# Sliding and causal attention: the sums of probabilities and values move 65 and 17 columns instead of 128

## The chip, the cores and the metric

The kernel runs on 1 core of a Trainium2 chip. Times are device microseconds (us) of one execution of the whole program. Engines are named as in the profile: PE is TensorE's matmuls, PEld its weight loads, DVE is VectorE, ACT is ScalarE, POOL is GpSimd, SP is SyncE.

## The reference, cut to what matters

A decoder of two layers runs over 8 sequences of 128 positions with 256 features, in f32. Layer 0 is sliding-window attention (32 query heads, 8 key and value heads of 64 features), cross-attention with an adapter (32 heads of 8 features) and a mixture of 16 experts. Layer 1 is causal attention (16 heads of 16 features), a quantised cross-attention and a gated feed-forward block. A residual and a layer norm follow each part. The change touches the last product before the output projection in the two attentions:

```python
# layer 0, sliding attention (masks: causal, and at most 64 positions back)
probs = jax.nn.softmax(scores, axis=-1)
attn = jnp.einsum('bhqk,bhkd->bhqd', probs, v_rep)
...
# layer 1, causal attention
attn = jax.nn.softmax(scores, axis=-1)
out = jnp.einsum('bnqk,bnkd->bnqd', attn, v)
```

## The kernel before, in words

One tile is one sequence: 128 positions on 128 partitions. There are 8 tiles, and a program in a fixed order, written out by hand, for each engine; engines wait for each other on semaphores that count finished work.

Probabilities are computed without their division by the row's sum. Each head's values carry one column of ones behind them, so that the sum of probabilities and values gives the head's output and the row's sum at once: 64 + 1 = 65 columns in the sliding attention, 8 + 1 = 9 in the cross-attention, 16 + 1 = 17 in the causal one. VectorE then takes the reciprocal of the last column and multiplies (L1338 and L1339 for the sliding heads). A group is four heads (GH); TensorE turns the four probability tiles of a group (L1890, transposes), ScalarE copies them to probsT (L887), and TensorE multiplies them with the values: the turned probabilities are the weights (128x128, f32), the values are what moves.

In the sliding sums (head_sums, kind "a", L1955) and the causal sums (group_sum, L1940) the moving operand is not a head's 65 or 17 columns but WIDE = 128 columns that begin at that head: they run on into the next heads' values. What the further columns give is not read. In the sliding attention each head has 128 columns of a PSUM bank of its own; in the causal one the heads stand 17 columns apart and each head's matmul overwrites what its predecessor wrote beyond its own 17. The value buffers (v_all, and v_wide of each lane) are longer by what the last head runs over. The cross-attention's sums (L1959) have it the other way round: the values with 9 columns are the weights, and the probabilities move.

Layer 0 goes tile by tile. A heads phase (heads_phase(b)) of tile b takes the cross-attention of tile b (kind "x", 16 groups) and, for b below 7, mixes in the sliding attention of tile b + 1 (kind "a", 8 groups) in an order written out in MIXED; these are the seven mixed blocks. Beside the experts (beside_experts(b)) the projections and transposes of the next tiles are laid between the experts' matmuls. The sliding attention of tile 0 runs in an opening of its own (opening). dense(bank, count) issues matmuls of the identity that nobody reads. In the sliding sums, group g waits until VectorE has read the group before it.

Layer 1's causal stage runs in steps, one tile entering per step; in a step TensorE works on three or four tiles: projections of one, scores and sums of the next (each in two halves of two groups, causal_scores and causal_sums), output and query projection of the one before. After it come the quantised cross-attention (scores L2385, sums L2399) and the feed-forward block.

Every f32 matmul of the program stands in the trace as two records, each with a weight load of its own.

Of the kernel before, what the change touches and what calls it, by code (L numbers as in the profile page):

```python
# [26 lines left out]
P = 128  # L27
# [3 lines left out]
H0, KV0, HD0 = 32, 8, 64  # L31
HX, HDX = 32, 8
H1, HD1 = 16, 16
# [7 lines left out]
GH = 4  # L41
# [8 lines left out]
XB = 3  # L50
FBS = [2, 2, 1, 1]
FB0 = [sum(FBS[:j]) for j in range(len(FBS))]
WIDE = 128
GX = HX // GH
G1 = H1 // GH

# [188 lines left out]
def head0(g, i):  # L245
    return 8 * (g // 2) + g % 2 + 2 * i


def headx(g, i):
    return 4 * (4 * (g // 4) + i) + g % 4  # L250


def head1(g, i):
    return 4 * i + g
# [55 lines left out]
def decoder(nc, a, mid, keys_dram, values_dram, out, debug=6):  # L310
    ctx = ExitStack()
    with ctx:
        def sb(name, shape, dt=F32):
            return ctx.enter_context(nc.sbuf_tensor(name, shape, dt))
# [125 lines left out]


        nv0, nvx = KV0 * (HD0 + 1), HX * (HDX + 1)
        v_all = sb("v_all", [P, nv0 + 2 * nvx + WIDE])
        v0_wide, vx_wide, avx_wide = v_all[:, 0:], v_all[:, nv0:], v_all[:, nv0 + nvx:]
        v0 = v0_wide[:, 0:KV0 * (HD0 + 1)].rearrange("p (h d) -> p h d", h=KV0)
        probs = sb("probs", [P, 4, 512])
        probsT = sb("probsT", [P, 2, 512])
        row_max = sb("row_max", [P, 4, GH])
# [10 lines left out]
        qk_pad = big[:, 0:2 * HX * PAD].rearrange("p (h d) -> p h d", d=PAD)  # L459
        qkT = bigT[:, 0:16, :]  # L460
        ak_pad = kdup[:].rearrange("p a b c -> p (a b c)").rearrange("p (h d) -> p h d", d=PAD)
        vx, avx = (w[:, 0:HX * (HDX + 1)].rearrange("p (h d) -> p h d", h=HX) for w in (vx_wide, avx_wide))

        o0T = [bigT[:, 8:12, :], bigT[:, 12:16, :], bigT[:, 16:20, :], bigT[:, 0:4, :]]
        att = sb("att", [P, D])
# [14 lines left out]
        ps_o = ps("ps_o", [P, 2, 512])  # L480
# [13 lines left out]
        def sliding_bank(t, g):  # L494

            return ps_o[:, 1 if t else g % 2, :]
# [73 lines left out]
        L0, L1 = Layer(sem, "0", T0, P0), Layer(sem, "1", T1, P1)  # L570
# [29 lines left out]
        scaled_scales = sem("scaled_scales")  # L600


        nv1 = H1 * (HD1 + 1) + WIDE - HD1 - 1

        def pads(ap):
            return ap.rearrange("p (h d) -> p h d", d=PAD)
# [7 lines left out]
        def region(t):  # L614
# [26 lines left out]
        N4, N5, N6 = (Norms(sem, f"_{n}", *zip(*((r, rest.take(6), rest.take(2), rest.take(1)) for r in pair)))  # L641
                      for n, pair in ((4, (res[:], dups.take(D))), (5, (xa[:], dups.take(D))),
                                      (6, (free.take(D), free.take(D)))))
        assert nv1 >= (H1 - 1) * (HD1 + 1) + WIDE
        for used in (rest, freed, outs, keys, dups, free, *homes):
            assert used.at <= used.ap.shape[-1]

# [3 lines left out]
        def lane_of(t):  # L651
            return lanes[t % LANES]
# [1209 lines left out]
        def _(pe):  # L1862
# [30 lines left out]
            def taken(L, key):  # L1893
                pe.wait_ge(L.trans_taken, L.t.done(0, key))

            def dense(bank, count):

                for _ in range(count):
                    nc.tensor.matmul(bank.rearrange("p (a b) -> p a b", a=4), ident_b[:],
                                     ident_b[:].unsqueeze(1).broadcast_to([P, 4, P]), start=True, stop=True)  # L1900
# [36 lines left out]
            def group_sum(L, b, g, dst, v):  # L1937
                pe.wait_ge(L.trans_taken, L.t.done(0, ("p", g)))
                for i in range(GH):
                    ins = nc.tensor.matmul(dst(i), probsT[:, g % 2, i * P:(i + 1) * P], v(i), start=True, stop=True)  # L1940
                ins.then_inc(L.summed, 1)

            def head_sums(group):
                kind, t, g = group
                at = G0.at[group]
                if kind == "a":
                    if t or g >= 2:
                        pe.wait_ge(out0_ready, t * KV0 + (g if t else g - 1))
                elif g % 4 == 0 and t * 4 + g // 4:
                    pe.wait_ge(oT_ready, t * 4 + g // 4)  # L1950
                taken(L0, ("p", *group))
                for i in range(GH):
                    turned_probs = probsT[:, at % 2, i * P:(i + 1) * P]
                    if kind == "a":
                        ins = nc.tensor.matmul(sliding_bank(t, g)[:, i * WIDE:(i + 1) * WIDE], turned_probs,  # L1955
                                               wide(v0_wide, head0(g, i) // 4, HD0 + 1), start=True, stop=True)
                    else:

                        ins = nc.tensor.matmul(ps_o[PAD * i:PAD * i + HDX + 1, 0, g % 4 * P:(g % 4 + 1) * P],  # L1959
                                               (vx if g < GX else avx)[:, headx(g % GX, i), :], turned_probs,  # L1960
                                               start=True, stop=True)
                ins.then_inc(L0.summed, 1)

            def wide(ap, n, w):

                return ap[:, n * w:n * w + WIDE]

            def x_transpose(key, x):
                transpose(L0, key, lambda k: x[:, k * P:(k + 1) * P], KD,
# [189 lines left out]
            def opening():  # L2159
                pe.wait_ge(ld_w["k0"], 16)  # L2160
                project_in(0, "k")
                pe.wait_ge(ld_w["q0"], 16)
                project_in(0, "q0")
                pe.wait_ge(ld_w["v0"], 16)
                project_in(0, "v")
                pe.wait_ge(ld_w["q123"], 16)
                project_in(0, "q1")
                k0_transposes(0)
                q0_transposes(0, 0)
                pe.wait_ge(ld_ctx, 16)  # L2170
                pe.wait_ge(ld_w["ctx0"], 16 * 2)
                project(L0, ("ck", 0), ctxT, w_x, D, D)

                pe.wait_ge(dve_done, 1)
                taken(L0, ("q0", 0, 0))
                pair_scores(("a", 0, 0))
                project(L0, ("cv", 0), ctxT, w_x, 2 * D, D)
                project_in(0, "q2")
                ak_transposes(0)
                project_in(0, "q3")  # L2180
                q0_transposes(0, 1)
                probs_transposes(0)
                taken(L0, ("q0", 0, 1))
                pair_scores(("a", 0, 2))
                probs_transposes(1)
                pair_sums(0)
                project_in(1, "k")
                q0_transposes(0, 2)
                probs_transposes(2)
                taken(L0, ("q0", 0, 2))  # L2190
                pair_scores(("a", 0, 4))
                probs_transposes(3)
                pair_sums(1)
                o0_turn(0, 0)
                project_in(1, "q0")
                q0_transposes(0, 3)
                probs_transposes(4)
                taken(L0, ("q0", 0, 3))
                pair_scores(("a", 0, 6))
                probs_transposes(5)  # L2200
                pair_sums(2)
                o0_turn(0, 1)
                project_in(1, "q1")
                pe.wait_ge(ld_kv2, 16 * 2)
                project(L0, ("k2", 0), ctxT, w_kv2, 0, D)
                probs_transposes(6)
                probs_transposes(7)
                pair_sums(3)
                o0_turn(0, 2)
                out0(0, range(0, 12))  # L2210
                o0_turn(0, 3)
                project(L0, ("v2", 0), ctxT, w_kv2, D, D)
                out0(0, range(12, 16))
                k0_transposes(1)
                project_in(1, "q2")
                q0_transposes(1, 0)
                x_transpose(("x1", 0), xa)
                q0_transposes(1, 1)
                pe.wait_ge(ld_w["att0"], 16 * 2)
                project_qkx(0)  # L2220
                project_in(1, "q3")
                project(L0, ("vx", 0), xT[1], w_x, 2 * D, D)
                for j in range(4):
                    qk_transposes(0, j)
                project_in(1, "v")
                q0_transposes(1, 2)
                c_transposes(0)
                q0_transposes(1, 3)
# [37 lines left out]
                    turn("p", G, lambda n: probs[:, G % 4, n * P:(n + 1) * P], GH)  # L2266

            def causal_sums(s, pair):
                w = HD1 + 1
                for G in (G1 * s + 2 * pair, G1 * s + 2 * pair + 1):  # L2270
                    group_sum(L1, 0, G, lambda n: wide(ps_o[:, s % 2, :], GH * (G % G1) + n, w),
                              lambda n: wide(lane_of(s).v_wide, head1(G % G1, n), w))

            for i in range(STEPS_A):
                p, s, q, r = at_a(i)
# [93 lines left out]
            for u in range(HEADS + SUM_LAG):  # L2369
                if u < HEADS:  # L2370
                    t, h = u // H1, u % H1
# [11 lines left out]
                    for n in range(2):  # L2383
                        r = slice(STK * n, STK * n + 3 * HD1)
                        ins = nc.tensor.matmul(psum[:, n, :], (own if h % 2 == n else other)[r, h // 2, :],  # L2385
                                               keys2T[r, h % 2, :, h // 2, :], start=True, stop=True)
                    ins.then_inc(s2, 1)
                if u >= SUM_LAG:
                    v = u - SUM_LAG
                    t, h = v // H1, v % H1  # L2390
# [7 lines left out]
                    for n in range(TILES):  # L2398
                        ins = nc.tensor.matmul(ps_p[:, av % 2, h * HD1:(h + 1) * HD1],  # L2399
                                               n2T[:, v % TURNS, n * P:(n + 1) * P].bitcast(FP16),  # L2400
                                               vals2[:, n, h * HD1:(h + 1) * HD1].bitcast(FP16), start=(n == 0),
                                               stop=(n == TILES - 1))

                    ins.then_inc(out2 if h < H1 - 1 else L1.proj, 1)
                t, h = u // H1, u % H1
# [122 lines left out]
```

## Time and profile before

| | |
|---|---|
| runs | 1417.89 us median of 3 (1417.55 to 1419.35) |
| profiled execution | 1417.26 us, of it 1415.5 us of span |
| mean granted TensorE clock | 0.907 |
| instructions | 24455 |

The span runs from the first to the last instruction. A granted clock of 1.00 is 2.4 GHz, one of 0.50 is 1.2 GHz; a mean between them is a stretch with some time at either level. Durations of matmuls in the trace are latencies, from start to result; matmuls are pipelined, so that the time which one of a series costs is read from the distance of starts.

### The profile page before, as it was taken

The numbers are of one execution on the slowest core, as the hardware profiler recorded it, in microseconds if no ns is written. First come the engines' busy times: TensorE is split into PE (matmuls) and PEld (weight loads), VectorE is DVE, ScalarE is ACT, GpSimd is POOL, SyncE is SP. The second block draws the span as 40 slices with busy tenths as digits, with TensorE's granted clock in tenths as the row PEclk, the third lists the DMA queues.
The fourth block names the chain that finished last, engine by engine and source line by source line (L and its number), as shares of the span: only waits on it lengthen the run. The fifth ranks groups of instructions, "written<-read, shape, count | busy, mean of one in ns | idle before, by whom it ended". The sixth has DMA issues, their size and how long they took to land.

```text
span 1415.5 us, 24455 instructions
## 1 busy us (share of the span) xinstructions
PE 1237.8 (87%) x9108; PEld 850.1 (60%) x9113; DVE 1046.5 (74%) x2349; ACT 675.3 (48%) x1286; POOL 135.1 (10%) x223
## 2 busy tenths in 40 slices
PE   6979999999999999999899999989899746677686
PEld 3747666766766766766676676656777623333344
DVE  6778578588677767858857775744888788889877
ACT  2336435434533633643553363442444358878751
POOL 2210010010011001002001100000000011111101
PEclk9989999999999999999999999999999955555588
DMA  7331002000100200200010013000300179989910
GB/s 240 154 105 63 12 12 66 13 1 16 63 12 16 62 12 12 66 12 5 26 49 12 12 63 120 20 23 24 78 8 9 31 124 167 173 151 181 166 23 30
DMA packets 176117, 86.06 MB, mean 61 GB/s; under 512 B 138240, under 2 KB 170368, under 8 KB 175744
## 3 DMA queue, kind: packets, MB, share of 16 engines
q1 hardware_dynamic: 174848, 84.13, 25.3%
q8 instruction: 74, 1.21, 0.4%
q10 hardware_dynamic: 1152, 0.36, 0.1%
q14 instruction: 43, 0.35, 0.1%
HBM read 43.57 MB, written 5.24 MB: 34 GB/s over the span
## 4 chain that ended last, share of the span: by engine, by line
PE 63%; DVE 19%; ACT 6%; issue 6%; DMA 5%; POOL 1%; SPq 0%; DVEq 0%; POOLq 0%; ACTq 0%
PE ps_t L1890 12%; PE ps_p L1874 11%; PE ps_s L2123 8%; PE ps_o L2040 5%; DMA w_moe<-w_moe 4%; PE ps_o L2030 4%; PE ps_o L1955 4%; PE ps_o L2123 3%; PE ps_p L1932 3%; DVE probs L1275 2%; ACT w_moe L1116 2%; PE ps_s L1932 2%; PE ps_o L1959 2%; DVE w_moe L1778 2%; DVE row_max L1281 1%
## 5 line engine op out<-in xcount | busy, mean ns | idle before, releaser
L1890 PE MATMUL ps_t<-ident,probs 128*128 128x128 f32 x1072 | 170.3, 280 | 28.5 <-ACT probs L1065 8.0
L925 ACT ACTIVATE probs<-probs 128x512 f32<-128x512 f32 x184 | 115.6, 628 | 136.6 <-DVE probs L1275 136.6
L1890 PEld LDWEIGHTS ps_t<-ident,probs 128*128 128x128 f32 x1072 | 123.2, 142 | 78.1 <-issue 37.9
L887 ACT ACTIVATE probsT<-ps_t 128x512 f32<-128x512 f32 x232 | 136.5, 589 | 64.0 <-PE ps_t L1890 63.8
L2123 PE MATMUL ps_s<-w_moe,xbT 128*128 128x352 f32 x352 | 122.1, 471 | 0.0
L1874 PE MATMUL ps_p<-w_qkv,xinT 128*128 128x512 f32 (+1 forms) x240 | 104.8, 560 | 11.4 <-DMA xinT<-in_xT 7.6
L2399 PEld LDWEIGHTS ps_p<-vals,w_moe 128*128 128x128 f16 x1024 | 37.2, 105 | 97.7 <-DMA w_moe<-w_moe 76.4
L831 POOL TENSOR_TENSOR rms<-mean_sq,neg_half 128x8 f32<-128x8 f32 x40 | 67.1, 1679 | 267.3 <-DVE mean_sq L1309 267.3
L887 ACT ACTIVATE bigT<-ps_t 128x512 f32<-128x512 f32 (+1 forms) x128 | 69.0, 553 | 33.3 <-PE ps_t L1890 31.4
L2399 PE MATMUL ps_p<-vals,w_moe 128*128 128x16 f16 x1024 | 48.2, 176 | 38.6 <-DMA w_moe<-w_moe 37.9
L2123 PEld LDWEIGHTS ps_s<-w_moe,xbT 128*128 128x128 f32 x352 | 64.0, 194 | 22.1 <-issue 1.5
L1955 PE MATMUL ps_o<-v_all,probsT 128*128 128x128 f32 x512 | 70.6, 282 | 6.6 <-DVE big L1339 6.2
L823 POOL TENSOR_TENSOR rstd<-mean_var,neg_half 128x1 f32<-128x1 f32 x24 | 15.7, 655 | 626.9 <-DVE mean_var L1233 626.9
L2040 PE MATMUL ps_o<-w_moe,bigT 128*128 128x256 f32 x288 | 70.8, 382 | 5.1 <-ACT bigT L887 5.1
L991 ACT ACTIVATE vals<-ps_s 128x176 f32<-128x176 f32 x88 | 27.9, 317 | 96.5 <-PE ps_s L2123 96.5
L1874 PEld LDWEIGHTS ps_p<-w_qkv,xinT 128*128 128x128 f32 x240 | 44.4, 192 | 47.8 <-issue 33.4
L1955 PEld LDWEIGHTS ps_o<-v_all,probsT 128*128 128x128 f32 x512 | 62.4, 192 | 12.7 <-DVE big L1339 11.2
L2040 PEld LDWEIGHTS ps_o<-w_moe,bigT 128*128 128x128 f32 x288 | 53.6, 190 | 20.8 <-ACT bigT L887 7.0
L1275 DVE TENSOR_TENSOR probs<-ps_p,row_max 128x512 f32<-128x512 f32 x88 | 60.2, 684 | 5.4 <-PE ps_s L1932 1.9
L1266 DVE TENSOR_TENSOR probs<-ps_s,mask_in 128x512 f32<-128x512 f32 x60 | 40.9, 681 | 27.5 <-PE ps_s L1932 27.5
L1116 ACT ACTIVATE w_moe<-ps_s,w_moe 128x1024 int16<-128x1024 f32 x43 | 51.7, 1203 | 19.7 <-POOL w_moe L862 19.2
L1778 DVE TENSOR_REDUCE w_moe<-ps_s 128x1 f32<-128x1024 f32 x43 | 52.5, 1220 | 10.9 <-PE ps_s L2385 10.2
(342 smaller groups left out, 2736.5 us busy)
## 6 DMA issues: line engine op xcount, KB each, us to landing
w_out<-in_wT_out SPq DMA_DIRECT2D x8, 2048.0 KB, 8.4
w_moe<-in_wT_gu SPq DMA_DIRECT2D x1, 5632.0 KB, 17.6
w_moe<-in_wT_down SPq DMA_DIRECT2D x1, 2816.0 KB, 10.2
keys<-keys2T SPq DMA_DIRECT2D x8, 256.0 KB, 2.0
keys2T<-keys SPq DMA_DIRECT2D x4, 512.0 KB, 10.4
w_moe<-w_moe SPq DMA_TRANSPOSE x128, 3.3
w_qkv<-in_wT_qkv SPq DMA_DIRECT2D x3, 512.0 KB, 4.9
w_qkv<-in_wT_qkv SPq DMA_DIRECT2D x1, 1536.0 KB, 8.3
```

What stands on the lines that cost most here:

```text
L887: nc.scalar.activation(dst, src.bitcast(BF16) if dst.dtype == BF16 else src, ACT.Copy)\
L925: nc.scalar.activation(probs[:, at % 4, :], probs[:, at % 4, :], ACT.Exp).then_inc(L0.exped, 1)
L1116: nc.scalar.activation(n2[:, u % TURNS], flat(shared_scores(u)[:]), ACT.Exp, scale=q2s[:, 0, h:h + 1], bias=lane_of(t).max2[:, 1, h:h + 1] ...
L1275: nc.vector.tensor_tensor(q, q if is_masked(ahead) else scores_of(last), row_max[:, last % 4, :].unsqueeze(2).broadcast_to([P, GH, P]), AL ...
L1778: nc.vector.tensor_reduce(max2[:, 0, h:h + 1], flat(shared_scores(u)[:]), X, ALU.max).then_inc(maxed2, 1)
L1874: ins = nc.tensor.matmul(ps_p[:, n % 2, 0:width], xTi[:, k, :], w[:, k, col:col + width], start=(k == 0), stop=(k == last - 1))
L1890: ins = nc.tensor.transpose(dst[:, i * P:(i + 1) * P], src(i), ident_b[:] if bf else ident[:])
L1932: ins = nc.tensor.matmul(score_bank(at + j)[:, i * P:(i + 1) * P], q, k, start=kind == "x", stop=kind == "x" or i == GH - 1)
L1955: ins = nc.tensor.matmul(sliding_bank(t, g)[:, i * WIDE:(i + 1) * WIDE], turned_probs, wide(v0_wide, head0(g, i) // 4, HD0 + 1), start=Tru ...
L2040: ins = nc.tensor.matmul(ps_d[:, 0:D], hT_block(k), w_down[:, k, :], start=(k == 0), stop=(k == FB - 1))
L2123: ins = nc.tensor.matmul(ps_e[e % XB][:, 0:2 * F], xT[2][:, k, :], w_gu[:, k, 2 * F * e:2 * F * (e + 1)], start=(k == 0), stop=(k == KD - 1))
L2399: ins = nc.tensor.matmul(ps_p[:, av % 2, h * HD1:(h + 1) * HD1], n2T[:, v % TURNS, n * P:(n + 1) * P].bitcast(FP16), vals2[:, n, h * HD1:( ...
```

## The change

The moving operand becomes a head's own columns: 65 in the sliding sums, 17 in the causal ones. WIDE and the buffers' extra columns go. In the sliding attention a head's result still begins at a multiple of 128 columns of its bank, and the columns behind its 65 are no longer written. In the opening one dense matmul over all 512 columns of ps_o's first bank is added, ahead of the first scores.

```diff
-WIDE = 128
...
-        v_all = sb("v_all", [P, nv0 + 2 * nvx + WIDE])
-        v0_wide, vx_wide, avx_wide = v_all[:, 0:], v_all[:, nv0:], v_all[:, nv0 + nvx:]
-        v0 = v0_wide[:, 0:KV0 * (HD0 + 1)].rearrange("p (h d) -> p h d", h=KV0)
+        v_all = sb("v_all", [P, nv0 + 2 * nvx])
+        v0 = v_all[:, 0:KV0 * (HD0 + 1)].rearrange("p (h d) -> p h d", h=KV0)
...
-        nv1 = H1 * (HD1 + 1) + WIDE - HD1 - 1
+        nv1 = H1 * (HD1 + 1)
...
-                        ins = nc.tensor.matmul(sliding_bank(t, g)[:, i * WIDE:(i + 1) * WIDE], turned_probs,
-                                               wide(v0_wide, head0(g, i) // 4, HD0 + 1), start=True, stop=True)
+                        ins = nc.tensor.matmul(sliding_bank(t, g)[:, i * P:i * P + HD0 + 1], turned_probs,
+                                               v0[:, head0(g, i) // 4, :], start=True, stop=True)
...
                 pe.wait_ge(dve_done, 1)
+
+                dense(ps_o[:, 0, :], 1)
                 taken(L0, ("q0", 0, 0))
                 pair_scores(("a", 0, 0))
...
-                w = HD1 + 1
+                sums = ps_o[:, s % 2, 0:H1 * (HD1 + 1)].rearrange("p (h d) -> p h d", h=H1)
                 for G in (G1 * s + 2 * pair, G1 * s + 2 * pair + 1):
-                    group_sum(L1, 0, G, lambda n: wide(ps_o[:, s % 2, :], GH * (G % G1) + n, w),
-                              lambda n: wide(lane_of(s).v_wide, head1(G % G1, n), w))
+                    group_sum(L1, 0, G, lambda n: sums[:, GH * (G % G1) + n, :],
+                              lambda n: lane_of(s).v[:, head1(G % G1, n), :])
```

## Rows read from the trace of the kernel before

**Rows 1.** The page: busy time by engine, and slices of the granted clock

```profile
PE 1237.8 (87%) x9108; PEld 850.1 (60%) x9113; DVE 1046.5 (74%) x2349; ACT 675.3 (48%) x1286; POOL 135.1 (10%) x223
...
PEclk9989999999999999999999999999999955555588
```

**Rows 2.** The chain that ended last: the page, and its pieces, 1060 to 1090 us

```profile
PE 63%; DVE 19%; ACT 6%; issue 6%; DMA 5%; POOL 1%; SPq 0%; DVEq 0%; POOLq 0%; ACTq 0%
PE ps_t L1890 12%; PE ps_p L1874 11%; PE ps_s L2123 8%; PE ps_o L2040 5%; DMA w_moe<-w_moe 4%; PE ps_o L2030 4%; PE ps_o L1955 4%; PE ps_o L2123 3%; PE ps_p L1932 3%; DVE probs L1275 2%; ACT w_moe L1116 2%; PE ps_s L1932 2%; PE ps_o L1959 2%; DVE w_moe L1778 2%; DVE row_max L1281 1%
...
1065.94 1.98 PE ps_o L1940 x16
```

**Rows 3.** Groups by shape: xcount | busy us, mean ns | idle us before, releasers

```profile
L1955 PE MATMUL ps_o<-v_all,probsT 128*128 128x128 f32 x512 | 70.6, 282 | 6.6 <-DVE big L1339 6.2 <-ACT probsT L887 0.4
...
L1955 PEld LDWEIGHTS ps_o<-v_all,probsT 128*128 128x128 f32 x512 | 62.4, 192 | 12.7 <-DVE big L1339 11.2 <-issue 0.6
...
L1940 PE MATMUL ps_o<-w_moe,probsT 128*128 128x128 f32 x256 | 32.0, 278 | 0.0
...
L1874 PE MATMUL ps_p<-w_router,xbT 128*128 128x16 f32 x32 | 4.9, 268 | 3.8 <-ACT xbT L887 3.8
...
L1899 PE MATMUL ps_t<-ident_b 128*128 128x512 bf16 x60 | 16.9, 394 | 0.0
...
L2399 PE MATMUL ps_p<-vals,w_moe 128*128 128x16 f16 x1024 | 48.2, 176 | 38.6 <-DMA w_moe<-w_moe 37.9
```

**Rows 4.** TensorE's timeline (start, us): one causal half, and the first router projection

```profile
1064.78 1.16 PE L2258 MATMUL ps_s<-bigT 16*128 16x128 f32 x16
1065.87 2.05 PE L1940 MATMUL ps_o<-w_moe,probsT 128*128 128x128 f32 x16
1067.76 1.03 PE L1874 MATMUL ps_p<-w_qkv,w_outx 128*128 128x256 f32 x4
...
160.50 0.62 PE L1874 MATMUL ps_p<-w_router,xbT 128*128 128x16 f32 x4 [0.47 <-ACT xbT L887]
160.96 0.54 PE L2123 MATMUL ps_s<-w_moe,xbT 128*128 128x352 f32 x1
```

**Rows 5.** Windows: length, busy us of PE, PEld, DVE, ACT, POOL; clock, DMA share, GB/s

```profile
160.50:278.04 117.54, 111.63 (x801) 80.37 (x801) 85.66 (x212) 53.19 (x107) 10.27 (x8) 0.99 0.09 27
278.04:394.32 116.28, 110.29 (x801) 79.72 (x801) 85.68 (x212) 53.07 (x107) 10.26 (x8) 1.00 0.09 28
215.50:218.90 3.40, 2.32 (x31) 1.53 (x29) 3.32 (x10) 1.71 (x4) 0.95 (x1) 1.00 0.09 34
218.90:222.40 3.50, 3.31 (x22) 1.76 (x24) 3.50 (x6) 2.15 (x5) 0.00 (x0) 0.51 0.01 4
799.20:802.60 3.40, 2.70 (x36) 1.92 (x32) 3.29 (x10) 1.20 (x4) 0.95 (x1) 1.00 0.02 5
802.60:809.40 6.80, 6.25 (x45) 4.28 (x38) 4.11 (x7) 3.14 (x6) 0.00 (x0) 0.50 0.05 19
985.00:1126.90 141.90, 124.89 (x977) 100.95 (x976) 116.96 (x283) 58.04 (x107) 4.44 (x8) 1.00 0.16 37
1126.90:1352.20 225.30, 150.38 (x1362) 67.78 (x1364) 186.76 (x248) 166.56 (x281) 39.48 (x136) 0.50 0.90 155
1057.09:1074.65 17.56, 15.98 (x129) 13.03 (x127) 14.97 (x39) 7.61 (x14) 0.55 (x1) 1.00 0.03 9
```

**Rows 6.** Opening: memset and the first mask's load (start, us); the memsets of L1727

```profile
0.76 1.12 POOL L818 MEMSET v_all<- 128x1224 f32 x1
...
23.08 0.13 PEld L1919 LDWEIGHTS ps_s<-mask_window,ident_b 128*128 128x128 bf16 x2 [0.28 <-issue]
...
L1727 DVE MEMSET w_moe<- x2: 378/378/378, 987.1 to 1000.5; 128x383 f32 x2
```

**Rows 7.** TensorE's timeline, 215 to 219 us

```profile
215.69 1.16 PE L1932 MATMUL ps_s<-bigT 8*128 8x128 f32 x16
...
218.11 0.41 PE L1959 MATMUL ps_o<-probsT,v_all 128*9 128x128 f32 x8
```

More of the change, by code:

```diff
@@ L461, in decoder @@
         ak_pad = kdup[:].rearrange("p a b c -> p (a b c)").rearrange("p (h d) -> p h d", d=PAD)
-        vx, avx = (w[:, 0:HX * (HDX + 1)].rearrange("p (h d) -> p h d", h=HX) for w in (vx_wide, avx_wide))
+        vx, avx = (v_all[:, nv0 + i * nvx:nv0 + (i + 1) * nvx].rearrange("p (h d) -> p h d", h=HX) for i in range(2))
         o0T = [bigT[:, 8:12, :], bigT[:, 12:16, :], bigT[:, 16:20, :], bigT[:, 0:4, :]]
@@ L643, in decoder @@
                                       (6, (free.take(D), free.take(D)))))
-        assert nv1 >= (H1 - 1) * (HD1 + 1) + WIDE
         for used in (rest, freed, outs, keys, dups, free, *homes):
@@ L1962, in head_sums @@
                 ins.then_inc(L0.summed, 1)
-            def wide(ap, n, w):
-                return ap[:, n * w:n * w + WIDE]
             def x_transpose(key, x):
```

## The prediction, made before the result

> **What bounds the kernel now.** I read five views, in this order. The page's busy times and its slices [rows 1] show TensorE busy in 87% of the span, and the granted clock: close to full nearly everywhere, and near half from slice 33 to slice 38. The chain of work [rows 2] gives TensorE 63% of the span, so whatever lengthens its work lengthens the kernel. The changed lines differ there: the sliding sums (L1955) are 4% of the whole chain, and of the causal sums (L1940), which run in two pieces of 16 passes per tile, one piece of 1.98 us per tile lies on the chain. The instruction groups [rows 3] show what a pass costs: each f32 matmul of the program is two records, a weight load and a pass for each half; there are 512 sliding and 256 causal records. Durations are latencies (275 to 282 ns), and the pitch has to be read from starts: in the timeline [rows 4] 16 causal passes begin at 1065.87 and the next group at 1067.76, so a pass costs 1.89 / 16 = 0.118 us. The windows [rows 5] give the clock by stretch: 1.00 over the causal stage (985 to 1126.9 us), 0.50 over the 225 us behind it.
>
> **The narrower sums themselves.** Removed are 63 of 128 moving columns in 512 passes and 111 of 128 in 256 passes. Does a pass get cheaper? Both keep f32 weights of 128 columns, and the weight loads stand one per pass, busy 62.4 of the 70.6 us of the sliding sums [rows 3]. The nearest row without wide moving data is the router's projection: 128x128 f32 weights, 16 moving columns [rows 3]. Its four passes begin at 160.50 and the next line's at 160.96 [rows 4]: 0.46 / 4 = 0.115 us. So with 16 columns a pass costs 0.115 us and with 128 it costs 0.118: the loads set the pace in both. 65 lies between 16 and 128, so both changed lines save between 0 and 0.003 us per pass: at most 512 x 0.003 = 1.5 us and 256 x 0.003 = 0.8 us. I take half for what is off the chain and for the column counts: -1 us (bounds 0 and -2.3). The result of a group comes some 10 ns earlier (268 against 278 ns), which is inside that.
>
> The Trainium skill, page "TensorE: Matmul & The Clock Gate", section "Back-to-back issue gap", gives a formula by which a matmul taken by itself is spaced by its moving columns, and it says that in a stream of load and matmul pairs both operations set the spacing. By the formula alone the passes would shrink almost with their columns, as the second rival prices it; by the router's row nothing is gained. I follow the row.
>
> **Memory and memsets.** v_all loses 128 of 1224 columns and each lane's values 111 of 383. The memset of v_all ends at 0.76 + 1.12 = 1.88 us; what waits for it, by way of VectorE, are the first scores, which begin with the mask at 23.08 [rows 6]: 0. The two lane memsets on VectorE take 378 ns each [rows 6]; by columns each loses 0.11 us, at most -0.2 in all on the chain: 0. Later tiles of SBUF move down; no row prices that, and nothing in these rows hangs on an address: 0.
>
> **The added matmul.** dense(ps_o, 1) puts one bf16 128x512 matmul into the opening, ahead of the wait for the first turned queries. Nothing is queued in front of it but the projection of ck; behind it stand the mask matmuls and scores of the first two groups. Its price is 16.9 / 60 = 0.28 us by the same helper's row [rows 3], at most its latency 0.39. Its cover: TensorE's load of the mask starts at 23.08 after 0.28 us of idling, waiting for the first turned queries [rows 6]. So 0 to +0.39; I take +0.1, most of it being covered.
>
> **The granted clock.** This is the term that decides. The clock has two levels in the rows, 1.00 (2.4 GHz) and 0.50 (1.2 GHz). What TensorE does before it falls is not always idling. From 215.5 to 218.9 us it is busy 2.32 of 3.40 us, and then the clock is at half until 222.4; from 799.2 to 802.6 it is busy 2.70 of 3.40, and the clock is at half until 809.4 [rows 5]. What ran there are x-head scores with 8 rows of weights and sums with 9 output columns, between transposes [rows 7]: instructions that keep the engine occupied and use little of the array. The long stretch at half is of the same kind: TensorE is busy 150.38 of 225.30 us [rows 5], and its commonest matmul moves 16 columns [rows 3]. The same work can also hold full clock: the block from 278.04 to 394.32 has the same heads phase, and its clock is 1.00 throughout [rows 5]. So thin work makes a fall possible, and where it lies decides.
>
> The change makes thin work out of full work. Of a causal tile's step (17.56 us, [rows 5]) the scores and sums of a half stand back to back: 1.16 us of scores with 16 rows, then 1.89 us of sums, until now full and then moving 17 columns [rows 4]. That happens twice per tile, 16 places. In the heads phases of the seven mixed blocks the sliding sums, until now the fullest work between x-head scores and 9-column sums, halve their columns in 56 groups.
>
> Price of one fall: the block from one router projection, at 160.50 [rows 4], to the next takes 117.54 us with the fall at 218.9, and the following block 116.28 without one [rows 5]: +1.26 us for 3.4 us at half clock. (All that could be lost in 3.4 us is 1.7.) The two falls in heads phases lasted 3.4 and 6.8 us, on average 1.5 times the first: 1.9 us each. Count: I take one of two causal places, 8, and about one per mixed block, 8 in all. Bounds: none, and all 16 causal places with two per block, 32. So +16 x 1.9 = +30.4 us, between 0 and +61.
>
> **Sum.** On the profiled execution's own 1417.26 us (span 1415.5 and 1.8 around it): -1.0 + 0.1 + 30.4 = 1446.8. The median of the runs, 1417.89, stands 0.6 above that execution, so the forecast for a median is 1447.4; I round to **1448 us**.
>
> **Rivals.** (1) *The clock holds.* For it: TensorE's occupation in the block of 278.04 to 394.32 is 110.29 of 116.28 us [rows 5], and the loads keep going at the same pitch whatever moves. Against it: the two falls that followed busy stretches. Time: 1417.9 - 0.9 = 1417. The Trainium skill, the same page, section "Why this matters for your kernels", advises to leave no idle gaps between bursts so that the clock isn't lost; by that rule this change, which opens no gap, costs nothing. The trace does not wholly agree: the fall at 802.6 followed a stretch with 2.70 of 3.40 us busy [rows 5].
>
> (2) *The other side: a pass costs what it moves.* If passes shrank with their columns, the sliding sums' 4% of the chain (56.6 us) would lose 63/128, 27.9 us, and the causal pieces on the chain, 8 x 1.98 = 15.8 us, would lose 111/128, 13.7 us: 1417.9 - 41.6 = 1376. It decides as soon as a pass goes below some 0.10 us. Against it: the router's 0.115 us with 16 columns, and the loads beside the passes.
>
> (3) *The causal stage falls and stays at half.* A step has TensorE busy 15.98 of 17.56 us [rows 5]; at half clock that is at most 32 us, +14.4 per step, for 8 steps +115: 1533. Against it: both falls of the heads phases were over within 6.8 us [rows 5], and a causal step holds transposes and projections of full width besides its thin pieces.
>
> **How the numbers follow.** Falls as priced: 0.75. Clock holds: 0.14. Cheaper passes: 0.07. Half clock throughout: 0.04. The likeliest case by itself runs from 8 falls of 1.26 us (+10, 1427) to the upper bound (+61, 1479). The range takes in the held clock and the upper bound: 1416 to 1480, which leaves out rivals 2 and 3 and a tail of 0.05, 0.16 in all. Slower by over 0.2% (2.8 us, about what a measurement of this kernel can tell from no change): 0.75 + 0.04 = 0.79 less 0.01 for very few falls, 0.78. The held clock is within 0.2% in 0.12 and faster in 0.02; with rival 2 faster has 0.09, and 0.01 more for smaller gains: 0.10.
>
> **What would show it.** Right: in the profile after, the changed lines keep a pitch of 0.11 to 0.12 us per pass and a latency near 265 to 270 ns; the mean granted clock falls from 0.907 to about 0.88 (16 falls of 5.1 us, 82 us more at half); new stretches at 0.50 stand in the heads phases and between 985 and 1127 us; blocks between router projections grow by about 2 us and causal steps by about 2. Wrong: blocks at 116.2 us and steps at 17.56 with a clock of 1.00 (rival 1); passes below 0.10 us (rival 2); steps of 30 us (rival 3). The count of falls is the weakest number: if thin work, once at half clock, keeps it there longer than the two falls of before did, the time goes above 1480.

## The result, and the profile after

The changed kernel is slower: 1436.56 us median of 4 runs (1433.13 to 1442.31) against 1417.75 of the kernel before on the same chip, a ratio of 1.0137 with a 95% interval of 1.0119 to 1.0155. The forecast was 1448 us in a range of 1416 to 1480. The profiled execution took 1442.31 us, the slowest of the four, 1440.5 of it span; its mean granted clock is 0.879, 0.907 before. Of the runs below, one of eight of `slide_only` (1456.94 us) and one of four of `causal_fill` (1462.50) were slow, over 1.5% above the fastest of the same kernel; they count in the medians and not in the ratios.

The page's slices of the granted clock and its busy times, after; to be read against [rows 1]:

```profile
PE 1271.9 (88%) x9114; PEld 874.9 (61%) x9114; DVE 1047.4 (73%) x2349; ACT 677.5 (47%) x1286; POOL 135.0 (9%) x223
...
PEclk9989999999899999999899899999888955555588
```

VectorE, ScalarE and GpSimd have the same work as before. TensorE is busy 34 us longer, although its matmuls move less, and single digits of 8 have appeared where there were nines.

Groups by shape, after, the lines that answer to [rows 3] (the sliding sums are now L1952, the causal ones L1937), and a causal half from TensorE's timeline, to be read against [rows 4]:

```profile
L1952 PE MATMUL ps_o<-v_all,probsT 128*128 128x65 f32 x512 | 68.9, 279 | 6.5 <-DVE big L1336 6.1 <-ACT probsT L884 0.4
...
L1937 PE MATMUL ps_o<-w_moe,probsT 128*128 128x17 f32 x256 | 31.1, 264 | 0.0
...
1087.09 1.16 PE L2253 MATMUL ps_s<-bigT 16*128 16x128 f32 x16
1088.18 1.96 PE L1937 MATMUL ps_o<-w_moe,probsT 128*128 128x17 f32 x16
1089.99 1.43 PE L1871 MATMUL ps_p<-w_qkv,w_outx 128*128 128x256 f32 x4
1091.21 0.63 PE L1887 MATMUL ps_t<-ident,w_moe 128*128 128x128 f32 x2
```

Sixteen causal passes take 1.81 us from start to start, 0.113 us each: seven times fewer columns, and 4% less time. Right behind them the projection of four 256-column passes takes 1.43 us, and 1.03 before [rows 4]. The windows (length, busy us of PE, PEld, DVE, ACT, POOL, clock, DMA share, GB/s) show where the 25.0 us between the two profiled spans lie:

```profile
0.00:163.13 163.13, 136.12 (x961) 95.11 (x961) 109.24 (x246) 65.27 (x117) 20.30 (x18) 0.94 0.35 122
163.13:1004.92 841.79, 797.84 (x5535) 570.72 (x5536) 585.42 (x1463) 366.21 (x744) 64.95 (x53) 0.97 0.09 30
1004.92:1152.10 147.18, 137.75 (x958) 112.14 (x958) 114.48 (x272) 57.41 (x105) 3.84 (x7) 0.86 0.14 33
1152.10:1440.50 288.40, 200.23 (x1660) 96.90 (x1660) 238.26 (x369) 188.62 (x320) 45.87 (x145) 0.59 0.70 125
...
163.13:279.01 115.88, 109.88 (x800) 79.52 (x800) 85.64 (x212) 53.17 (x107) 10.27 (x8) 1.00 0.09 28
279.01:400.61 121.60, 115.85 (x800) 84.39 (x801) 85.72 (x212) 53.37 (x107) 10.26 (x8) 0.94 0.08 26
400.61:517.85 117.24, 111.30 (x800) 80.25 (x800) 85.68 (x212) 53.20 (x107) 10.25 (x8) 0.99 0.09 27
...
1077.00:1080.40 3.40, 3.40 (x35) 2.79 (x35) 3.13 (x13) 0.60 (x1) 0.00 (x0) 1.00 0.00 0
1080.40:1083.80 3.40, 3.06 (x16) 2.52 (x15) 3.04 (x6) 2.04 (x4) 0.00 (x0) 0.50 0.00 0
```

The same four stretches of the kernel before (their ends are the first router projection, the first causal mask and the begin of the long stretch at half clock):

```profile
0.00:160.50 160.50, 133.45 (x961) 93.89 (x961) 109.25 (x246) 64.50 (x117) 20.41 (x18) 0.96 0.36 124
160.50:989.50 829.00, 784.58 (x5536) 561.40 (x5536) 585.31 (x1463) 365.03 (x744) 64.95 (x53) 0.99 0.10 31
989.50:1126.90 137.40, 121.38 (x958) 98.36 (x958) 114.93 (x277) 56.96 (x105) 3.84 (x7) 1.00 0.16 35
1126.90:1415.50 288.60, 198.42 (x1655) 96.42 (x1660) 236.98 (x365) 188.75 (x320) 45.90 (x145) 0.59 0.71 125
```

The opening costs 2.6 us more, layer 0's blocks 12.8, the causal stage 9.8, and what follows -0.2. Every stretch that grew has a lower clock, and the one block between router projections whose clock stayed at 1.00 did not grow (115.88 us; 116.28 before [rows 5]). The last two rows of after show one fall (the begin of a stretch at half clock): from 1077.0 to 1080.4 TensorE is occupied for the whole 3.40 us, and then the clock is at half. Its timeline there has the second sums, the next step's scores and, at half clock, a projection of 1.84 us:

```profile
1076.81 1.86 PE L1937 MATMUL ps_o<-w_moe,probsT 128*128 128x17 f32 x16
1078.52 0.59 PE L2246 MATMUL ps_s<-mask_causal,ident_b 128*128 128x512 bf16 x2
1079.04 1.16 PE L2253 MATMUL ps_s<-bigT 16*128 16x128 f32 x16
...
1082.28 1.84 PE L1871 MATMUL ps_p<-w_qkv,w_outx 128*128 128x256 f32 x4
```

Counted from the trace's record of the granted clock, before and after:

```
stretches at half clock (us at half)   before      after
opening, to the first router           2 (13.7)    4 (20.5)
layer 0's blocks, to the causal stage  4 (17.1)   12 (54.6)
causal stage                           0          10 (41.0)
whole span, us at half                  265         350
```

### The profile page after: what moved, and what is told of

It is laid out like the page before. It is cut to its first block, busy times and chain, and to the rows that moved or that the text cites. A ratio compares the mean times of both kernels' runs of the same rounds, so it can differ in the third digit from the quotient of the medians.

```text
span 1440.5 us, 24461 instructions
## 1 busy us (share of the span) xinstructions
PE 1271.9 (88%) x9114; PEld 874.9 (61%) x9114; DVE 1047.4 (73%) x2349; ACT 677.5 (47%) x1286; POOL 135.0 (9%) x223
## 4 chain that ended last, share of the span: by engine, by line
PE 66%; DVE 18%; issue 5%; ACT 5%; DMA 5%; POOL 1%; SPq 0%; DVEq 0%; POOLq 0%; ACTq 0%
PE ps_t L1887 14%; PE ps_p L1871 12%; PE ps_s L2116 7%; PE ps_o L2033 4%; DMA w_moe<-w_moe 4%; PE ps_o L2023 4%; PE ps_o L1952 3%; PE ps_o L2116 3%; PE ps_p L1929 3%; DVE w_moe L1775 3%; PE ps_s L1929 3%; PE ps_o L1956 3%; DVE probs L1272 2%; DVE row_max L1278 1%; ACT w_moe L1113 1%
## 5 line engine op out<-in xcount | busy, mean ns | idle before, releaser
L1887 PE MATMUL ps_t<-ident,probs 128*128 128x128 f32 x1072 | 180.9, 294 | 22.2 <-ACT probs L922 7.5
L1887 PEld LDWEIGHTS ps_t<-ident,probs 128*128 128x128 f32 x1072 | 133.0, 151 | 72.2 <-issue 40.8
L1871 PE MATMUL ps_p<-w_qkv,xinT 128*128 128x512 f32 (+1 forms) x240 | 108.5, 577 | 11.6 <-DMA xinT<-in_xT 7.8
L1952 PE MATMUL ps_o<-v_all,probsT 128*128 128x65 f32 x512 | 68.9, 279 | 6.5 <-DVE big L1336 6.1
L1952 PEld LDWEIGHTS ps_o<-v_all,probsT 128*128 128x128 f32 x512 | 64.2, 197 | 12.5 <-DVE big L1336 11.1
L1887 PE MATMUL ps_t<-ident,big 128*128 128x128 f32 x400 | 61.6, 285 | 1.0 <-DVE big L1321 0.5
```

Of the source, the lines that this page charges most:

```text
L1871: ins = nc.tensor.matmul(ps_p[:, n % 2, 0:width], xTi[:, k, :], w[:, k, col:col + width], start=(k == 0), stop=(k == last - 1))
L1887: ins = nc.tensor.transpose(dst[:, i * P:(i + 1) * P], src(i), ident_b[:] if bf else ident[:])
L1952: ins = nc.tensor.matmul(sliding_bank(t, g)[:, i * P:i * P + HD0 + 1], turned_probs, v0[:, head0(g, i) // 4, :], start=True, stop=True)
```

## Experiments

Ratios are to the kernel before, on the chip and in the job of that run. Theory: narrower sums make thin stretches, in which TensorE is occupied and the array little used, and behind them the clock falls. Rivals: where the smaller buffers lie; the added matmul; a cost of the sums themselves.

**The two halves alone.** `slide_only` narrows the sliding sums of the kernel before, `causal_only` its causal sums; buffers stay as they were.

```diff
 # slide_only: the sliding sums and the opening's dense matmul as changed; causal_sums as before
 # causal_only: causal_sums as changed; the sliding sums as before, no dense matmul
```

> The kernel before with the sliding sums alone at 65 columns (and the opening's dense matmul); the causal sums keep 128, and all buffers their size and place. Theory (the clock falls where the array is used thinly): the sliding part's share of the loss, which in the changed kernel's profile is 2.6 us in the opening and 12.8 us between the first router projection and the causal stage: a median of 1428 to 1435 us; new stretches at half clock in the heads phases, causal steps at 17.6 us with a clock of 1.00. Rival (the loss comes from where the smaller buffers lie): nothing is moved here, 1417 to 1419 us. Rival (a longer wait somewhere behind the narrower sums, without the clock): blocks longer at a clock of 1.00.

> The kernel before with the causal sums alone at 17 columns; sliding sums at 128, all buffers as before. Theory (the clock): the causal share, 9.8 us in the changed kernel's profile: a median of 1425 to 1430 us, heads-phase blocks at 116.2 us, causal steps at 18.5 to 19.5 us with some seven or eight stretches at half clock between 985 and 1140 us. Rival (placement): 1417 to 1419 us.

`slide_only` took 1423.97 us, 1.0076 (1.0049 to 1.0102); `causal_only` 1424.64 us, 1.0059 (1.0039 to 1.0079). The two add up to 1.35%, the changed kernel's 1.37%. Each shows its falls where its sums were narrowed. Windows of the causal stage and of one step in `slide_only`, then in `causal_only` the blocks up to the first fall of before in block 6, and two steps:

```profile
1005.57:1149.40 143.83, 123.78 (x974) 99.93 (x974) 118.26 (x289) 58.44 (x107) 4.40 (x8) 1.00 0.15 34
1038.03:1055.59 17.56, 15.98 (x129) 13.03 (x126) 14.98 (x39) 7.62 (x14) 0.55 (x1) 1.00 0.03 8
```

```profile
163.00:745.00 582.00, 552.09 (x4000) 398.94 (x3999) 427.93 (x1053) 265.78 (x533) 51.34 (x40) 1.00 0.09 28
...
1059.34:1076.89 17.55, 15.89 (x128) 12.96 (x128) 14.96 (x39) 7.62 (x14) 0.55 (x1) 1.00 0.03 9
1076.89:1095.57 18.68, 17.29 (x129) 14.37 (x128) 15.13 (x39) 7.62 (x14) 0.55 (x1) 0.91 0.03 8
```

A step with 17 columns and no fall takes 17.55 us, as with 128 columns [rows 5]; the next, with one fall, 18.68. So the narrower causal sums cost nothing by themselves, and a fall costs 1.13 us there. `slide_only` came out 4 us below its expectation at the median; its profiled execution, 1432.68 us, lies at the upper end of the runs in its ratio; that of `causal_only`, 1420.61, is the fastest of its five. So the two profiles show where the falls are, and the runs how much they cost.

**Placement.** `room_kept` has the narrow sums in the buffers of before.

```diff
 WIDE = 128
 v_all = sb("v_all", [P, nv0 + 2 * nvx + WIDE])
 nv1 = H1 * (HD1 + 1) + WIDE - HD1 - 1
 # and both sums, and the dense matmul, as changed
```

> The changed kernel's sums (65 and 17 columns, and the dense matmul) in the buffers of the kernel before: v_all and the lanes' values keep their 128 and 111 spare columns, so that every buffer lies where it lay before. Theory (the clock): the same time as the changed kernel, 1432 to 1442 us, clock 0.88. Rival (placement of the buffers): back at 1417 to 1419 us.

1431.51 us, 1.0116 (1.0094 to 1.0138), clock 0.886, 11 falls in layer 0's blocks and 7 in the causal stage. The loss stays with the buffers back in their places; the intervals of this and of the changed kernel overlap, so placement has no part that these runs can tell.

**The added matmul.** `open_dense` is the kernel before with that one line.

```diff
+                dense(ps_o[:, 0, :], 1)
                 taken(L0, ("q0", 0, 0))
```

> The kernel before with nothing but the added dense matmul in the opening. Theory (the sums' width alone decides, by the clock): within 0.2% of before, at most +0.4 us for the matmul. Rival (the gain of the run with 96 columns came from this matmul, not from the width): some 5 us faster than before, as that run was.

1418.01 us, 0.9997 (0.9984 to 1.0009): no difference that these runs can tell.

**Other widths.** `cols112`, `cols96` and `cols80` move that many columns in both sums; each head's place in its bank stays a multiple of 128 in the sliding attention.

```diff
-WIDE = 128
+WIDE = 96    # or 80, 112
-sliding_bank(t, g)[:, i * WIDE:(i + 1) * WIDE]
+sliding_bank(t, g)[:, i * P:i * P + WIDE]
+                dense(ps_o[:, 0, :], 1)    # in the opening, as changed
```

> Both sums move 96 columns. Theory (the clock): a pass still costs 0.112 us, since its weight load sets the pace, and the sums use three quarters of what they used: fewer falls than with 65 and 17, a median between both kernels, 1419 to 1430 us. Rival (a pass costs what it moves): a quarter of the passes' time less, some 10 us on the chain: 1405 to 1410 us.

> Both sums move 80 columns. Theory (narrower sums bring falls; passes are bound by their loads): falls reappear, between the runs with 96 and with 65 and 17 columns: 1412 to 1424 us where before stands at 1416 to 1418. Rival (96 columns were faster because a pass is cheaper the less it moves, and the falls belong to 17 columns alone): still faster than with 96, 1406 to 1410 us.

> Both sums move 112 columns. If the gain at 96 columns is the pitch of a pass (0.19 us per block of 64 sliding passes) together with falls that don't come, and the pitch is set by the weight load from some width below 128 on: as fast as with 96, 1409 to 1413 us, blocks at 116.1 us. If it grows evenly with the width: half of the gain, 1413 to 1416 us.

All three are faster than before: 112 columns 1411.12 us, 0.9953 (0.9938 to 0.9968); 96 columns 1410.76, 0.9965 (0.9952 to 0.9978); 80 columns 1412.4, 0.9961 (0.9946 to 0.9977), with the widest spread of the three (1405.81 to 1416.88). I had expected 96 columns to lie between both kernels, which was wrong; 112 came out as its expectation had it, and 80 at the lower end of what the theory had given. With 80 columns one fall stands in a later block (at 685.0 us) and one in the causal stage (at 1108.2); 65 and 17 columns had 11 to 13 in layer 0's blocks and 7 to 10 in the causal stage, in the profiles of the changed kernel, `room_kept` and the two halves. Where the gain lies is seen in blocks. One without a fall and block 6, for 112 columns and for 96; of 80 columns one without and one with a fall:

```profile
279.37:395.57 116.20, 110.20 (x800) 79.64 (x800) 85.71 (x212) 53.10 (x107) 10.27 (x8) 1.00 0.09 28
744.08:860.25 116.17, 110.17 (x800) 79.64 (x800) 85.65 (x212) 53.22 (x107) 10.27 (x8) 1.00 0.13 42
```

```profile
279.26:395.34 116.08, 110.09 (x801) 79.67 (x801) 85.66 (x212) 53.07 (x107) 10.26 (x8) 1.00 0.09 28
743.52:859.58 116.06, 110.05 (x801) 79.66 (x801) 85.65 (x212) 53.19 (x107) 10.26 (x8) 1.00 0.13 42
```

```profile
279.29:395.32 116.03, 110.01 (x801) 79.53 (x801) 85.72 (x212) 53.09 (x107) 10.27 (x8) 1.00 0.09 28
627.29:744.24 116.95, 111.21 (x800) 79.86 (x800) 85.67 (x212) 53.22 (x107) 10.27 (x8) 0.99 0.09 27
```

Block 6 and the last block of the kernel before:

```profile
743.05:863.60 120.55, 114.66 (x800) 82.58 (x800) 85.85 (x212) 53.35 (x107) 10.26 (x8) 0.96 0.12 41
863.60:948.19 84.59, 78.96 (x579) 52.46 (x579) 51.67 (x137) 35.45 (x74) 1.65 (x3) 1.00 0.16 47
```

The pass gives little: against 116.28 [rows 5], 0.08 us per block at 112 columns, 0.20 at 96, 0.25 at 80 and, in the changed kernel's block without a fall, 0.40 at 65, of 64 sliding passes each, so 0.001 to 0.006 us per pass. The larger part is block 6, 120.55 us before with its falls at 744.6 and 802.6 and 116.06 to 116.17 without them: 4.4 us. Those falls lie also in the runs of `open_dense` and `causal_only`, where the sliding sums have 128 columns. Why fewer columns keep them away isn't settled: the fall at 744.6 does not follow sliding sums at all, so their width can't be all of it. Nor does the pair belong to block 6. In the profile of `no_fill` (below), whose edit begins only in the last tile, it stands one block earlier, at 629.5 and 687.5 us, and block 6 has one fall:

```profile
627.91:748.48 120.57, 114.66 (x801) 82.61 (x801) 85.86 (x212) 53.35 (x107) 10.26 (x8) 0.96 0.08 27
```

So blocks with the same instructions have these falls or not, and what decides it is open. The fastest runs of the kernel before, in the job of `cols96`, took 1410.43 to 1411.68 us at clocks of 0.911 and 0.912, as `cols96` does at its median (1410.76): that the width gains more than such an execution of the kernel before isn't shown.

**Fills.** `no_fill` takes away what the kernel before spends on dense matmuls in the last tile's heads phase. `causal_fill` puts such matmuls into the causal steps of the changed kernel; `gaps96` puts them into gaps of layer 0 with 96 columns.

```diff
 # no_fill, from the kernel before
-                                  fill=3 if b == LAST else 0,
+                                  fill=0,
 # causal_fill, from the changed kernel
-                    turn("p", G, lambda n: probs[...], GH)
+                    transpose(L1, ("p", G), lambda n: probs[...], GH, fill=2, ready=(L1.exped, G + 1))
 # gaps96, from cols96
-                                  fill=3 if b == LAST else 0,
+                                  fill=3 if b == LAST else 2 if s in (2, 3) else 0,
+                if following:
+                    dense(ps_s[:, 0, :], 3)    # ahead of the transposes for the router
```

> The kernel before without the 48 dense matmuls that stand before the transposes of probabilities in the last tile's heads phase; nothing else changes, and the sums are not touched. Theory (the clock follows how much of the array is used): less work, but falls to half clock appear in the last heads phase, whose block takes 84.6 us before: 1 to 6 us longer. Rival (filling work is only a cost, the clock cares for idle gaps alone): the same or up to 2 us faster, with the clock at 1.00 there.

> The changed kernel with two dense matmuls before each of the four transposes of probabilities of a causal step, where TensorE mostly waits for ScalarE; sums stay at 65 and 17 columns. Theory (the clock): 16 more matmuls of 512 columns per two steps give back part of the work: fewer falls between 1005 and 1150 us than the nine of the changed kernel, the causal stage 3 to 7 us shorter than its 147 us, a total of 1425 to 1433 us. Rival (the loss in the causal stage has nothing to do with the clock): each step gains up to 1.7 us of matmuls, the stage takes 147 to 160 us.

> The kernel with 96 moving columns, and dense matmuls where TensorE idles in layer 0: two before the second and third transposes of a heads phase, three before the transposes ahead of the router. Theory (the clock): the falls that the kernel before shows at 218.9, 744.6 and 802.6 us can't come back, 1406 to 1411 us. Rival (the fills are on the path): up to 8 x 1.5 = 12 us longer, 1411 to 1423 us.

`no_fill`: 1414.06 us, 0.9971 (0.9956 to 0.9986), faster. The fall came as the theory said, and the time went the other way:

```profile
866.03:946.15 80.12, 72.27 (x531) 49.50 (x531) 51.78 (x137) 34.97 (x74) 1.64 (x3) 0.96 0.16 49
909.50:912.90 3.40, 1.73 (x25) 1.14 (x23) 3.40 (x7) 2.01 (x4) 0.00 (x0) 0.98 0.28 87
912.80:919.60 6.80, 6.80 (x54) 4.33 (x54) 6.50 (x12) 3.63 (x7) 0.00 (x0) 0.50 0.06 20
```

The block takes 80.12 us with 6.8 us at half clock, and 84.59 at full clock with the fills. TensorE's work there leaves room (busy 1.73 of 3.40 us ahead of the fall); the fills cost 4.5 us more than the fall that they prevent.

`causal_fill`: 1445.44 us, 1.0180 (1.0145 to 1.0215), no better than the changed kernel, whose interval it overlaps. The falls did not go away: ten in the causal stage, as many as without the fills (the expectation had counted nine), and the stage takes 155.19 us, 8.0 more. The stage, one of its steps, and the projection behind the first scores, in the timeline:

```profile
997.31:1152.50 155.19, 147.25 (x1027) 117.31 (x1028) 116.55 (x280) 57.54 (x105) 3.84 (x7) 0.89 0.14 31
1051.02:1071.90 20.88, 20.45 (x136) 16.38 (x136) 15.14 (x39) 7.72 (x14) 0.55 (x1) 0.84 0.02 7
...
1060.75 1.16 PE L2253 MATMUL ps_s<-bigT 16*128 16x128 f32 x16
1061.84 1.96 PE L1937 MATMUL ps_o<-w_moe,probsT 128*128 128x17 f32 x16
1063.65 1.94 PE L1871 MATMUL ps_p<-w_qkv,xinT 128*128 128x256 f32 x4
```

The fills stand between the turns, the thin stretch stands elsewhere, and the clock falls at its end as before: the projection behind the sums at 1063.65 takes 1.94 us, at half clock. `gaps96`: 1412.72 us, 0.9962 (0.9947 to 0.9976), the same as `cols96` and above the range that the theory had given. Every block was at 116.1 us, the falls of layer 0's blocks were gone but one, and that gained nothing on `cols96`, which had one as well.

**The same work in another order.** `order_split` moves two projections of a causal step of the changed kernel, so that scores and sums no longer touch.

```diff
 causal_scores(s, 1)
+project(L1, ("k1", p), ...)    # was ahead of causal_scores(s, 1)
 causal_sums(s, 0)
 ...
 causal_sums(s, 1)
+project(L1, ("q2", q), ...)    # was ahead of causal_sums(s, 1)
 # next step: causal_scores(s, 0)
```

> The changed kernel (65 and 17 columns) with two projections of a causal step moved, no work added or taken away: the key projection stands between the second scores and the first sums, and the query projection between the second sums and the next step's scores, so that scores and sums no longer follow each other. Theory (a thin stretch in one piece makes the clock fall; the run with fills elsewhere in the step kept all its falls): at most three falls in the causal stage and 138 to 142 us for it instead of 147, a total of 1425 to 1433 us. Rival (the mean over a step decides): seven to ten falls as before, the stage at 146 to 149 us. Rival (the order costs by itself): no falls, but steps above 18 us at a clock of 1.00.

1455.76 us, 1.0267 (1.0227 to 1.0306): slower still, and no clean answer. Part of a step in TensorE's timeline:

```profile
1053.16 0.44 PE L1887 MATMUL ps_t<-ident,ctxT 128*128 128x128 f32 x2
1056.12 0.69 PE L1887 MATMUL ps_t<-ident,att 128*128 128x128 f32 x2 [2.52 <-DVE att L1675]
...
1062.47 1.13 PE L1871 MATMUL ps_p<-w_qkv,xinT 128*128 128x256 f32 x4
1063.44 1.85 PE L1937 MATMUL ps_o<-w_moe,probsT 128*128 128x17 f32 x16
1065.14 1.11 PE L1871 MATMUL ps_p<-w_qkv,xinT 128*128 128x256 f32 x4
```

The later query projection made VectorE late for the next heads. Its work on the queries waited 2.02 us for that projection and stands ahead of the heads in its order:

```profile
1051.82 0.42 DVE L1690 TENSOR_TENSOR w_moe<-ps_p,w_qkv 128x256 f32<-128x256 f32 x1 [2.02 <-PE ps_p L1871]
```

TensorE then waits 2.52 us for the heads in this step, and the clock falls in that wait (at 1055.5). At the other place, where the key projection now stands between scores and sums, the projection behind the sums takes 1.11 us, not 1.43 or 1.94, and none of the five steps from 1030.79 to 1136.29 has a fall there. That half speaks for the thin stretch; but the steps are longer for another reason. Moving the key projection alone was not tried.

**The best of them.** `best96` is `cols96` without the fills of the last tile.

```diff
+WIDE = 96, as in cols96
-                                  fill=3 if b == LAST else 0,
+                                  fill=0,
```

> The kernel with 96 columns, and without the 48 dense matmuls of the last tile's heads phase. The gains of both (5 us and 4 us) lie in different stages. Theory: they add up, 1405 to 1409 us, the last block at 80 to 83 us. Rival (with narrower sums the last block stays at half clock for long once its fills are gone): above 1411 us.

1406.8 us, 0.9925 (0.9910 to 0.9940): faster than both kernels. Its block 6 takes 116.09 us and its last block 80.12, as in the two runs that it joins.

## Why the prediction was right, point by point

**A pass costs its weight load: right.** 0.113 us after for 17 columns. The term was -1 us for all, in bounds of 0 and -2.3. The changed kernel's one block without a fall is 0.40 us shorter than before, which makes -2.8 for the seven mixed ones (an estimate, from one block), and a causal step without a fall gave 0.01. That is a little beyond the bound, and far from rival 2, which is out.

**Buffers and the added matmul: taken at 0 and +0.1.** `room_kept` and `open_dense` show no part that they can tell; both intervals are wider than +0.1 us.

**The narrower sums bring falls of the clock: right, and shown by its parts.** `slide_only` and `causal_only` each had more falls than before in the stages whose sums they narrowed, and in no other; blocks and steps without a fall did not grow. The places in a causal step were the two per tile that were counted: behind the scores with the first sums, and behind the second sums with the next step's scores (the prediction had scores first in both). Rival 1 is out. So is the advice on idle gaps, taken as enough by itself (the Trainium skill, "TensorE: Matmul & The Clock Gate", section "Why this matters for your kernels"): TensorE was occupied without a gap from 1077.0 to 1080.4 us, and then the clock fell. Rival 3 didn't come: between two falls the clock returned. That thin work is the reason is in part argued: fills away from the thin stretch left the falls, and parting scores and sums took them away in one of two places, in a run that had new waits. No run stands between 80 and 65 columns, and 65 and 17 are also the only odd widths.

**The size: too large.** The forecast was +30.4 us for 16 falls of 1.9 us; the median is 18.8 us above that of before, and the profiled execution, the slowest of its four, 25.0 us. In that pair 85 us more are at half clock (82 forecast). That this comes so near is in part luck: there are 20 more stretches and not 16, and they last 4.3 us on average, not 5.1. (The sum, 1447.4, rounds to 1447 and not to 1448; nothing hangs on that.) Layer 0's blocks have 8 more falls, as forecast, for 12.8 us, 1.6 each net of what the passes gave. Without that the price of 1.9 us held: the six blocks from the first router projection to the seventh,

```profile
163.13:880.72 717.59, 682.35 (x4801) 491.99 (x4801) 514.40 (x1267) 320.33 (x642) 61.55 (x48) 0.96 0.09 29
```

take 22.3 us more than six times 115.88, with 12 falls, 1.86 each. The causal stage has 10 instead of 8, but for 9.8 us, 0.98 each. The opening has two that I had not counted, with 2.6 us. The term that was mis-sized is the price in the causal stage: I carried the 1.9 us of the heads phases over to steps, where it measured 0.98. That TensorE, occupied 15.98 of 17.56 us of a step [rows 5], makes up part of a fall in its waits would explain it; no run shows that.

**One reason went unused.** That the cost has a width at which it turns I did not see: with 80, 96 and 112 columns the median is lower than with 128. I priced two widths and reasoned as if the way between them were even.

## What to carry to other kernels

Where a weight load sets the pace of matmuls, moving fewer columns saves almost nothing, and the columns that are moved for nothing may be what holds the clock: look for a lower granted clock right behind the shortened work before looking for a new wait. Price falls and fills in the stage where they stand, since a fill on the path can cost more than the fall that it prevents (4.5 us here), and fills away from the thin stretch prevented none here. A width between the two extremes is worth a run.

## What the runs showed of the hardware that was not expected

A TensorE that the profile shows as fully occupied can lose its clock: 3.40 of 3.40 us busy, then 0.50. Falls differ from execution to execution of one kernel: 18 runs of the kernel before in one job took 1410.43 to 1418.72 us, those up to 1412 us with mean clocks of 0.911 or 0.912, those from 1416.1 us on with 0.905 to 0.907, so that some 5 us of its own median go with falls that only some executions have. And f32 passes with 128-column weights hardly get closer with fewer moving columns: a pass of the causal first sums takes 0.118 us with 128 and 0.113 with 17, and one of the router's projection 0.115 with 16 [rows 4].
